# A third tile's convolution in the gaps of the tail, and context products between score steps

**Trace summary.** How to read it: one execution, slowest core, us unless ns; L and a number is a source line. 1 busy time by engine, 2 the same in 40 slices (tenths; PEclk the granted TensorE clock), 3 DMA queues, 4 the chain that set the end, 5 groups by cost and what they waited for, 6 DMA issues and landing times.

```text
span 174.2 us, 2681 instructions; the slowest of 8 cores (170.0 to 174.2 us)
## 1 busy us (share of the span) xinstructions
PE 142.2 (82%) x982; PEld 98.0 (56%) x982; DVE 111.3 (64%) x189; ACT 76.8 (44%) x152; POOL 91.1 (52%) x79
## 2 busy tenths in 40 slices
PE   0897897797999989999999895799999995474930
PEld 0466886585765635655555463567776772342710
DVE  6876456625443489357558589268938899855930
ACT  3454313339463435753783979425345641201010
POOL 5271000042558384747747899509454999873030
PEclk9999999789999999999999999789999999655585
DMA  3666299800005100000000000000000010034012
GB/s 38 204 155 148 75 264 348 283 5 0 0 0 136 52 0 2 4 0 0 0 4 2 0 0 4 0 0 2 4 0 0 0 66 0 0 136 165 4 54 78
DMA packets 3571, 9.71 MB, mean 56 GB/s; under 512 B 480, under 2 KB 480, under 8 KB 3552
## 3 DMA queue, kind: packets, MB, share of 16 engines
q1 hardware_dynamic: 2272, 5.25, 10.3%
q0 software_dynamic: 1280, 4.23, 8.3%
HBM read 7.38 MB, written 2.10 MB: 54 GB/s over the span
## 4 chain that ended last, share of the span: by engine, by line
PE 50%; DVE 32%; issue 6%; ACT 3%; DMA 3%; POOL 2%; POOLq 0%; DVEq 0%; ACTq 0%
DVE neg_max_short L1572 9%; DVE bank L1591 8%; DVE weights_then_rows L1627 8%; PE pair L1299 8%; PE bank L1276 7%; PE pair L1237 6%; PE pair L1313 6%; PE bank L1215 4%; PE pair L1215 4%; PE pair L1265 3%; DMA xg<-x_rows,token_at 3%; PE bank L1322 2%; DVE weights_then_rows L1624 2%; DVE bank L1594 2%; PE bank L1286 2%
## 5 line engine op out<-in xcount | busy, mean ns | idle before, releaser
L1745 POOL TENSOR_TENSOR prob_sum_short<-prob_sum_short,prob_short 128x768 f32<-128x768 f32 (+1 forms) x24 | 35.4, 1475 | 35.2 <-ACT prob_short L1422 33.4
L1572 DVE TENSOR_REDUCE neg_max_short<-pair 128x2 f32<-128x576 f32 x40 | 29.8, 756 | 18.4 <-PE pair L1237 18.3
L1422 ACT ACTIVATE prob_short<-pair,tail 128x768 f32<-128x768 f32 (+1 forms) x40 | 28.6, 737 | 25.3 <-PE pair L1265 22.6
L1627 DVE SCALAR_TENSOR_TENSOR weights_then_rows<-xg,weights_then_rows 128x512 f32<-128x512 f32 x28 | 27.2, 996 | 0.5
L1265 PE MATMUL pair<-q_parts_short 64*128 64x384 f32 (+1 forms) x240 | 25.1, 317 | 1.4 <-ACT shift_short L1413 0.8
L1276 PE MATMUL bank<-prob_short,v_short 128*64 128x384 f32 (+1 forms) x160 | 24.6, 422 | 0.0
L1745 POOL TENSOR_TENSOR prob_sum_short<-prob_short 128x768 f32<-128x768 f32 (+1 forms) x8 | 11.9, 1491 | 22.8 <-ACT prob_short L1422 22.7
L1265 PEld LDWEIGHTS pair<-q_parts_short 64*128 64x128 f32 x240 | 18.6, 189 | 6.8 <-issue 5.3
L1237 PE MATMUL pair<-q_parts_short 64*128 64x288 f32 x80 | 15.1, 390 | 6.4 <-DVE neg_max_short L1572 4.8
L1237 PEld LDWEIGHTS pair<-q_parts_short 64*128 64x128 f32 x80 | 7.4, 187 | 18.3 <-DVE neg_max_short L1572 11.8
L1591 DVE RECIPROCAL bank<-bank 128x384 f32<-128x384 f32 (+1 forms) x8 | 15.7, 1961 | 3.0 <-PE bank L1286 2.9
(11 more groups left out here) (123 smaller groups left out, 240.7 us busy)
## 6 DMA issues: line engine op xcount, KB each, us to landing
x_by_channel<-x SPq DMA_DIRECT2D x2, 1024.0 KB, 10.1
weights_then_rows<-wqT SPq DMA_DIRECT2D x1, 1024.0 KB
weights_then_rows<-woT SPq DMA_DIRECT2D x1, 1024.0 KB, 13.7
wo_by_row<-wo SPq DMA_DIRECT2D x1, 1024.0 KB, 15.9
xg<-x_rows,token_at POOLq DMA_INDIRECT x8, 5.1
out<-weights_then_rows,token_at POOLq DMA_INDIRECT x8
mask<-maskT SPq DMA_DIRECT2D x1, 4.0 KB, 1.9
```

Source lines behind the costliest of these rows:

```text
L1422: taken(nc.scalar.activation(r.prob[:, step % PROBS, :, 0:nq], s[:, :, 0:nq], ACT.Exp, bias=m.tail[:, i:i + 1], scale=SCALE), ("S", u, i))
L1572: taken(nc.vector.tensor_reduce(r.neg_max[:, u % 2, a, :, i - tiles_of(u)[0]], s[:, :, 0:HALF], AX.X, ALU.max, negate=True), ("M", u, i, a))
L1627: ins = nc.vector.scalar_tensor_tensor(y, m.xg[:, j, tap:tap + D], m.xg[:, j, PAD + D + tap:PAD + D + tap + 1], y, ALU.mult, ALU.add)
L1745: nc.gpsimd.tensor_tensor(total, first, r.prob[:, step % PROBS, :, 0:nq], ALU.add).then_inc(m.summed, 1)
```

**Timings so far.**

| | us |
|---|---|
| time, median of 3 runs | 175.92 (175.6 to 176.22) |
| the profiled execution's own time | 176.29 |
| its span on the slowest core (core 2) | 174.2 |
| spans of the 8 cores | 170.0 to 174.2 |
| mean granted TensorE clock, 8 cores | 0.917 to 0.952 |
| busy: PE / DVE / ACT / POOL | 142.2 / 111.3 / 76.8 / 91.1 |

**Reference program.**

```python
q = xt @ Wq.T;  qh = q.reshape(B, T, NH, dk).transpose(0, 2, 1, 3)
scores = scale * jnp.einsum('bhqd,bhkd->bhqk', qh, qh)
logits = (scores * cmask + (1.0 - cmask) * NEG) * rmask
attn = jax.nn.softmax(logits, axis=-1)
ctx = jnp.einsum('bhqk,bhkd->bhqd', attn, qh)
out = ctx.transpose(0, 2, 1, 3).reshape(B, T, D) @ Wo.T
x = x + transpose(out)
x = x + depthwise_causal_conv(x, cond_2048[:, None, :])   # 8 taps per token
```

**Change tried.** Within batches (0,1) and (2,3) of every unit, TensorE does one context product after each score step, ahead of the side work, where it did both contexts after it. The convolution of tile 2 leaves unit 7 and is cut in two halves, which stand in the tail between the last output rows and before tile 4. GpSimd's additions come in another order and earlier, with tile 7 ahead of most others, and ScalarE's products and spread taps go with them; chunks of Wo are split in the opposite order; tile 7 is stored in unit 6. In the last unit, GpSimd's sum stops at key tile 3 and the denominator takes tile 4's probabilities by a second pair of products. VectorE normalises ahead of its convolution steps where it did so behind them. Units and sizes are unchanged.

```diff
@@ -38,16 +38,17 @@
     2 * (((0, 0, 0), (0, 0, 0), (0, 0)),)
 KINDS = "T", "Q", "M", "V", "SH", "S", "O", "W", "C", "F", "MEAN", "MB", "DEN"
 TENSOR_TILES, POOL_TILES, LAST_TENSOR = (0, 2, 4), (7,), 4
-SPREAD_AT = PAIRS - 1, PAIRS, PAIRS + 1
+SPREAD_AT = PAIRS - 1, PAIRS + 1, PAIRS + 2
 TAP_ORDER = (PAD,) + tuple(range(PAD))
 CONV_STEPS = [(j, tap) for tap in TAP_ORDER for j in (5, 6)] + [(j, tap) for j in (1, 3) for tap in TAP_ORDER]
 CONV_BY = 5 * ((0, 0, 0),) + ((2, 5, 8), (11, 14, 17), (20, 22, 24))
-EXTRAS = [(j, None) for j in (5, 6, 0, 1, 2, 3, 4, 7)] + [(7, tap) for tap in range(PAD)]
-EXTRAS_BY = 0, 0, 0, 2, 5, 8, 12, 15
+EXTRAS = [(5, None), (6, None), (7, None), (0, None), (7, 0), (7, 1), (7, 2), (1, None), (7, 3), (7, 4), (2, None),
+          (7, 5), (7, 6), (3, None), (4, None)]
+EXTRAS_BY = 0, 0, 3, 6, 9, 12, 15, 15
 MADE = [(j, tap) for j, tap in EXTRAS if j < NT or tap is not None]
 PRODUCTS = 3
-MADE_BY = (0, 0, 0), (0, 0, 0), (0, 0, 0), (0, 0, 1), (2, 3, 3), (4, 5, 5), (6, 8, 9), (10, 11, 12)
-STORES = (), (), (), (), (), (), (0,), (5, 6), (1, 7, 2, 4, 3)
+MADE_BY = (0, 0, 0), (0, 0, 0), (0, 1, 1), (1, 2, 3), (4, 5, 6), (7, 8, 9), (10, 11, 12), (12, 12, 12)
+STORES = (), (), (), (), (), (), (7, 0), (5, 6), (1, 2, 4, 3)
 GROUPS = (0, 1), (1, 3), (3, 5), (5, TT)
 FOUND_BANKS = 3, 1, 3, 1
 WARM = 2, 2, 3, 2
@@ -1077,8 +1078,7 @@
                 (5, 2): [(("W", 1), 5), (("A", 0), None)],
                 (6, 0): [(("W", 2), 4)],
                 (6, 1): [(("C", 0), 5), (("A", 2), None)],
-                (7, 0): [(("C", 2), 5)],
-                (7, 1): [(("W", 3), 4), (("W", 4), 5)]}
+                (7, 1): [(("W", 4), 4), (("W", 3), 5)]}
         for u in range(UNITS - 1):
             side[u, 2] = [(("SH", u + 1), 2 * ((u * NT + NT) % 2))] + side.get((u, 2), [])
         self.opening = [key for key, _ in opening]
@@ -1107,6 +1107,7 @@
                 if b == 1 and u:
                     self._add(("DEN", u - 1), N_BANK)
         self._add(("DEN", UNITS - 1), N_BANK)
+        self._add(("C", 2), 1)
         self._add(("C", LAST_TENSOR), 0)
 
     def _add(self, key, bank):
@@ -1281,10 +1282,16 @@
     def denominators(u):
         nq = queries_of(u)[1] - queries_of(u)[0]
         s = claim(("DEN", u))
-        pe.wait_ge(m.summed, summed_to(u, NT - 1))
-        for hh in range(2):
-            last = nc.tensor.matmul(s[hh * DK:(hh + 1) * DK, 0:nq], m.ones[:, 0:DK],
-                                    r.prob_sum[:, u % 2, hh, 0:nq], start=True, stop=True)
+        terms = [r.prob_sum[:, u % 2]]
+        if u == UNITS - 1:
+            pe.wait_ge(m.summed, summed_to(u, NT - 2))
+            terms.append(r.prob[:, (u * NT + NT - 1) % PROBS])
+        else:
+            pe.wait_ge(m.summed, summed_to(u, NT - 1))
+        for n, term in enumerate(terms):
+            for hh in range(2):
+                last = nc.tensor.matmul(s[hh * DK:(hh + 1) * DK, 0:nq], m.ones[:, 0:DK], term[:, hh, 0:nq],
+                                        start=n == 0, stop=n == len(terms) - 1)
         made(last, ("DEN", u))
 
     def output_rows(j, pairs):
@@ -1301,18 +1308,27 @@
         if pairs[-1] == PAIRS - 1:
             made(last, ("W", j))
 
+    def convolve_part(j, part):
+
+        turn = TENSOR_TILES.index(j)
+        if part:
+            pe.wait_ge(m.rows_low, turn + 1)
+            rows = r.rows_lo[turn]
+        else:
+            claim(("C", j))
+            pe.wait_ge(m.taps_spread, (turn + 1) * TAPS)
+            pe.wait_ge(m.rows_high, turn + 1)
+            rows = r.rows_hi[turn]
+        y = m.banks[order.banks["C", j][0]]
+        for tap in range(TAPS):
+            last = nc.tensor.matmul(y, r.tap_diag[turn][:, tap, :], rows[:, tap:tap + D],
+                                    start=part == 0 and tap == 0, stop=part == 1 and tap == TAPS - 1)
+        if part:
+            made(last, ("C", j))
+
     def convolve(j):
-
-        y, turn = claim(("C", j)), TENSOR_TILES.index(j)
-        pe.wait_ge(m.taps_spread, (turn + 1) * TAPS)
-        pe.wait_ge(m.rows_high, turn + 1)
-        for part, rows in enumerate((r.rows_hi[turn], r.rows_lo[turn])):
-            if part:
-                pe.wait_ge(m.rows_low, turn + 1)
-            for tap in range(TAPS):
-                last = nc.tensor.matmul(y, r.tap_diag[turn][:, tap, :], rows[:, tap:tap + D],
-                                        start=part == 0 and tap == 0, stop=part == 1 and tap == TAPS - 1)
-        made(last, ("C", j))
+        convolve_part(j, 0)
+        convolve_part(j, 1)
 
     def mean_values():
 
@@ -1364,10 +1380,14 @@
                     work(key)
                 if spot < len(steps):
                     scores(u, steps[spot])
+                    if b < 2:
+                        for step in contexts_at(u, b)[spot:spot + 1]:
+                            context(*step)
             for key in order.side[u, b]:
                 work(key)
-            for step in contexts_at(u, b):
-                context(*step)
+            if b == 2:
+                for step in contexts_at(u, b):
+                    context(*step)
             if b == 1 and u:
                 denominators(u - 1)
     for i in BATCHES[-1]:
@@ -1375,8 +1395,10 @@
     denominators(UNITS - 1)
     output_rows(4, [2])
     output_rows(3, [2])
+    convolve_part(2, 0)
     output_rows(4, [3])
     output_rows(3, [3])
+    convolve_part(2, 1)
     convolve(LAST_TENSOR)
 
 
@@ -1521,7 +1543,7 @@
             if u == 0 and b < 2:
                 channel_means(b)
             if u < DC and b == 2:
-                high_of_wo(u)
+                high_of_wo(DC - 1 - u)
             products_to(MADE_BY[u][b])
             for turn, at in enumerate(SPREAD_AT):
                 if u == at:
@@ -1530,6 +1552,7 @@
     raw_context(UNITS - 1)
     high_of_context(UNITS - 1)
     high_of_attended(LAST_TENSOR)
+    copy_convolved(2)
     copy_convolved(LAST_TENSOR)
 
 
@@ -1676,9 +1699,9 @@
                 choose(nc, dve, m, len(GROUPS) - 1)
             if b == 2 and u > PAIRS:
                 low_of_context(u - 1)
-            conv_to(CONV_BY[u][b])
             if b == 1 and u:
                 normalise(u - 1)
+            conv_to(CONV_BY[u][b])
     normalise(UNITS - 1)
     low_of_context(UNITS - 1)
     add_attended(4)
@@ -1704,7 +1727,7 @@
         scatter(j)
 
     def low_of_wo_chunk(c):
-        pool.wait_ge(m.wo_high, c + 1)
+        pool.wait_ge(m.wo_high, DC - c)
         nc.gpsimd.tensor_tensor(m.wo_lo[:, c, :], m.wo_t[:, c, :], f32(m.wo_hi[:, c, :]),
                                 ALU.subtract).then_inc(m.wo_low, 1)
 
@@ -1732,7 +1755,7 @@
     for u in range(UNITS):
         nq = queries_of(u)[1] - queries_of(u)[0]
         total = r.prob_sum[:, u % 2, :, 0:nq]
-        for i in range(1, NT):
+        for i in range(1, NT if u < UNITS - 1 else NT - 1):
             step = u * NT + i
             pool.wait_ge(m.taken["S"], step + 1)
             if i == 1:
@@ -1747,7 +1770,7 @@
             pool.wait_ge(m.taken["F"], 1)
             gather(nc, pool, m, len(GROUPS) - 1)
         if u < DC:
-            low_of_wo_chunk(u)
+            low_of_wo_chunk(DC - 1 - u)
         for n in range(done, EXTRAS_BY[u]):
             extra(n)
         done = EXTRAS_BY[u]
```

**Forecast.** TensorE was taken as nearly always busy up to about 140 us, VectorE as setting the pace from 141 us. 175.9 - 1.5 (context products) - 1.5 (VectorE) - 2.0 (tail) + 0.5 (overrun) = 171.4 us, range 168.8 to 174.6.

**Outcome.** The edit cost 4.6% of the run time.

The changed kernel took 184.05 us (median of 4 runs, 182.54 to 185.17) against 175.83 us before: a ratio of 1.046, 95% interval 1.038 to 1.054. It is slower, by 8.2 us. In some executions the cores of one die run slower than the others; three kernels further down have too few runs without that for an interval and stand with the range of all runs, and one such run (192.63 us) of the second filler kernel is left out of its range.

A forecast was written before the change was run, and what follows sets the result against it.

The forecast's parts named there:

- The failed step: Up to about 140 us: a context product between two maxima products gives VectorE time to reduce; gain 1.5 us.
- ScalarE's earlier copy: First context product of a unit asks earlier for ScalarE's copy of the unit before; some waits stay, no separate size.
- The last unit and the tail: From 141 us: reciprocal ahead of two convolution steps, GpSimd's additions gone, 1.5 us; tile 4 faster, about 2 us.
- less 0.5 us: Tail: the amount given back if the first half of tile 2's convolution overruns its gap.
- The way to slower that was named: Before the tail: TensorE idles longer, clock stays low, tile 2 costs 6.7 us, VectorE swallows gains; about 177 us, slower 0.11.

The follow-up runs named there:

- second filler kernel: Changed kernel plus products nobody reads where TensorE waits, in units 4 and 5 written to the denominators' bank, three more in unit 5: 180.24 us, ratio 1.026.

**Why the prediction was wrong.**

The forecast was 171.4 us, with 0.11 for slower; measured were 184.05 us. The failed step is one: that a context product between two maxima products gains 1.5 us, with nothing put down for taking it away from where it stood.

- **The step that failed.** The forecast took TensorE's waits for VectorE's maxima (3.6 us in 13 waits) as the loss, and the context product as what fills them. These waits did shrink, by 1.4 us, to 2.2 us in 5. But the context products came from somewhere: they had stood behind the side work, where they covered ScalarE's copies of the values, VectorE's reduction of the last maxima and its mean. The forecast asked what they would cover and not what they had covered. With them gone the denominator of unit 1 waits 2.14 us instead of 0.70, and maxima products behind side work or behind each other wait 0.5 to 0.86 us. With the context products alone put back the kernel took 171.69 us, 12.4 us less; with them alone moved, the kernel before took 188.39 us, 12.6 us more. So the move is the main cause of the loss: it cost about 12.5 us, the rest of the change gained 4.1 us, and that leaves the 8.2 us measured.
- **Why it cost 12 us, when the waits hardly grew.** From 50 us to the last unit TensorE's waits sum to 6.3 us before and 7.1 us after. TensorE's idle time in the span fell from 32.0 to 28.7 us, and its busy time rose from 142.2 to 153.9 us: the loss is in products that run longer. Between 60 and 130 us it was equally busy on the same core (63.4 us after, 63.7 us before) at a clock of 0.78 instead of 0.95, and got 389 instead of 466 products done. An estimate of the shares: for units 1 to 6, measured from one unit's shift products to the next unit's, the slowest core took 97.6 us, and 84.3 us with the context products put back. Adding up for each unit the shortest time that any core needed gives 88.1 and 83.4 us. The difference of these sums, 4.7 us, is what every core pays: pauses and changes between scores and contexts (0.65 us of it in unit 6, 15.95 us for 15.30, with the clock full in both), and in unit 5, where no core of the changed kernel kept the full clock, a part of the clock too. The other 8 to 9 us are the clock.
- **How far the clock is shown.** Products that nobody reads, put into the pauses, kept the clock at 1.00 in 60 to 100 us on every core and brought the time down by 3.8 us, to 180.24 us, with more work done; a first set of them, which waited 1.33 us for an exponential in unit 4, had kept that clock too but gained nothing (184.53 us). In unit 5 they stood behind pauses of 0.87 and 1.36 us of their own, and the clock fell behind these on most cores; that the dip there comes from pauses is therefore argued and not shown. On two of the eight cores it did not fall behind the same 0.87 us, and unit 5 took 14.3 us there instead of 17.5 to 17.7. The Trainium skill, "TensorE: Matmul & The Clock Gate", section "A second HAM failure mode: psum-queue depth-cycling", tells of a kernel that cycled through PSUM banks, in which TensorE's short idle times between groups of products were frequent enough to make the clock swing between its two levels. The changed kernel's trace agrees: the longest pause in units 4 and 5 is about 0.9 us on every core, and the clock of 110 to 120 us is 0.50 to 0.72 on all 8 cores.
- **ScalarE's earlier copy** of the raw context was named in the forecast as a reason for a smaller gain. It cost 0.16 us once.
- **The last unit and the tail** held, and were sized too small. Forecast were 1.5 us from VectorE, whose reciprocal goes ahead of two convolution steps, and 2.0 us from tile 4, whose products should run at a higher clock once tile 2's fill the gaps ahead of them, less 0.5 us: 3.0 us. Without the moved context products the kernel gained 4.1 us (175.75 to 171.69). Tile 4 took 4.05 us for 6.5 (forecast 4.2), tile 2's halves 2.04 and 2.03 us at full speed, and the four VectorE steps behind the reciprocal 0.77 us each for 1.21 to 1.33. The shares of the single parts were not run apart.
- **The way to slower that was named** (TensorE idle for longer ahead of the tail and its clock low behind that, about 177 us) was the wrong place. In the changed kernel TensorE does wait 4.3 us ahead of the tail, but it waited 4.4 us there before; its first output rows run at the lower clock, but tile 2's first half then takes 2.67 us and everything behind it runs at full speed.

**What to carry to other kernels.**

Before moving work into a gap, ask what it covers where it stands now: list what the next instructions there wait for, and price those waits as new ones. On TensorE compare the sum of the waits and the granted clock stretch by stretch: here the sum of the waits grew by 0.8 us, while by the estimate above the clock cost 8 to 9 us. Look also at what runs behind a pause: here the clock was back within about 3 us where output rows followed, and stayed low for 20 us where score and context products did. No run tested that comparison by itself. When two changes come together, run each without the other; here one gained 4.1 us under the other's loss of about 12.5 us.

**What the runs showed of the hardware.**

In the changed kernel the granted clock fell to 1.2 GHz behind a single pause of 2.14 us, and in places behind pauses of 0.86 and 0.52 us. On its slowest core it then stayed low for longer than the pause: about 6 us in unit 1 (65.3 to 71.8 us), 4 us in unit 3 (91.8 to 95.7 us), about 20 us in units 4 and 5 (105.6 to 126 us). TensorE was busy nearly all of that time (18.7 us of the last 20.4); in the last of these stretches the clock rose while the output rows ran. The cores, which run the same program with nearly the same pauses, are not granted the same clock: behind the 2.14 us it fell on six of eight, and in 100 to 110 us it was 1.00 on cores 2, 4 and 6 and 0.63 to 0.83 on the other five. Along with it the spans spread: 176.6 to 177.5 us on cores 2, 3, 4 and 6, 178.9 to 182.6 us on the rest; before the change they spread from 170.0 to 174.2 us. The slowest of eight sets the time.
